# Reordering VectorE's and GpSimd's work in the first steps of a four-layer kernel

## The diff under test

Five things change. The statistics of quad 0 stand ahead of the reciprocals of the smoothing row. The statistics and roots of quads 2 and 3 move from ahead of the loop to steps 1 and 4, and normalising these quads from steps 0 and 2 to steps 2 and 5. GpSimd's lower part of the first context piece moves behind the centring of the first half of the weights, and that of the second piece ahead of the root of quad 1. The mean of the weights is had by a product with a constant tile instead of with an immediate number. GpSimd fills that tile at the start.

```diff
+        mean = sb("mean", [128, 4])
...
-                v.tensor_scalar(m, m, 1.0 / 128, None, ALU.mult).then_inc(s_wmean, 1)
+                v.tensor_tensor(m, m, mean[:, 0:n], ALU.mult).then_inc(s_wmean, 1)
...
+            dve_variances(v, 0)
             v.wait_ge(s_sr, 16)
             v.reciprocal(SRR, SR).then_inc(*vs.up())
             v.wait_ge(*vs.at())
             v.tensor_tensor(SRR[:, 128:256], SRR[:, 128:256], SR[:, 0:128], ALU.mult).then_inc(s_sc, 1)
-            dve_variances(v, 0)
             dve_normalised(v, 0)
...
-            dve_variances(v, 2)
-            dve_variances(v, 3)
             for n in range(N + 9):
...
-                if n in (0, 2):
-                    dve_normalised(v, 2 + n // 2)
+                if n in (1, 4):
+                    dve_variances(v, 2 + n // 4)
+                if n in (2, 5):
+                    dve_normalised(v, 2 + n // 5)
...
         def pool_attention_0(p):
+            p.memset(mean[:], 1.0 / 128).then_inc(*ps.up())
...
             pool_quad_root(p, 0)
+            pool_first_weights_centre(p, 0)
             pool_context(p, 0)
-            pool_first_weights_centre(p, 0)
             pool_first_weights_centre(p, 1)
...
                 if k == 3:
+                    pool_context(p, 1)
                     pool_quad_root(p, 1)
-                    pool_context(p, 1)
-            pool_quad_root(p, 2)
-            pool_quad_root(p, 3)
             for n in range(N + 9):
...
+                if n in (1, 4):
+                    pool_quad_root(p, 2 + n // 4)
                 if n == 1:
                     pool_weights_proj(p, 0)
```

## What the kernel has to compute

```
def _ln(x, w, b):
    mu = jnp.mean(x, axis=-1, keepdims=True)
    var = jnp.mean(jnp.square(x - mu), axis=-1, keepdims=True)
    return (x - mu) * jax.lax.rsqrt(var + EPS) * w + b
...
ln_out = _ln(hidden_states, ln_w, ln_b)
q = _fp8_linear_pertensor(ln_out, wq, wq_scale, q_in_scale).reshape(b, s, g, hpg, d)
q = _ln(q, qln_w, qln_b)
...
kvx = jnp.einsum('bsi,oi->bso', cond, w_kv_x)
...
cat = jnp.concatenate([core, xout], axis=-1)
catq = _div_clamp_fp8(cat, proj_smooth)
return jnp.einsum('bsi,oi->bso', catq, wproj) * (proj_in_scale * proj_w_scale)
```

## Where the time went without the edit

| what | value |
|---|---|
| time, median of 3 runs | 1309.68 us (1309.32 to 1312.75) |
| time of the profiled execution | 1310.19 us |
| span of the profiled execution | 1308.5 us |
| TensorE matmul busy | 1229.1 us, 94% |
| VectorE busy | 1102.6 us, 84% |
| ScalarE busy | 982.4 us, 75% |
| GpSimd busy | 706.2 us, 54% |
| chain of waits, by engine | TensorE 72%, VectorE 14%, GpSimd 3%, DMA 3% |

### One profiled run, no edit

One profiled execution on the slowest core, in us unless ns is written; L12 is line 12 of the kernel. 1 busy time (PEld: TensorE's weight loads), 2 busy tenths in 40 slices (PEclk: granted clock), 3 DMA queues, 4 the chain that ended last, 5 costly groups with the idle time before them and its releaser, 6 DMA issues.

```text
span 1308.5 us, 28707 instructions
## 1 busy us (share of the span) xinstructions
PE 1229.1 (94%) x10612; PEld 1082.2 (83%) x10612; DVE 1102.6 (84%) x2220; ACT 982.4 (75%) x2186; POOL 706.2 (54%) x614
## 2 busy tenths in 40 slices
PE   1678999999999999999999999999999999997998
PEld 1568899999999999999999999987877555555998
DVE  8989979999989999988999998996677778876654
ACT  5799888789998789897788998765443466673875
POOL 5667555647556556655655644434210356564685
PEclk9889999999999999999999999999999999998999
DMA  4222232231222322223221110212096623135762
GB/s 150 83 65 78 98 93 76 77 81 46 70 79 73 92 69 62 69 62 85 72 88 41 34 39 26 67 48 79 20 158 148 134 47 75 47 103 188 258 229 77
DMA packets 117513, 114.02 MB, mean 87 GB/s; under 512 B 12411, under 2 KB 102491, under 8 KB 116768
## 3 DMA queue, kind: packets, MB, share of 16 engines
q1 hardware_dynamic: 115152, 106.11, 29.2%
q0 software_dynamic: 2048, 6.05, 1.3%
q10 hardware_dynamic: 176, 0.04, 0.0%
HBM read 80.20 MB, written 32.00 MB: 86 GB/s over the span
## 4 chain that ended last, share of the span: by engine, by line
PE 72%; DVE 14%; POOL 3%; issue 3%; ACT 3%; DMA 3%; SPq 1%; POOLq 0%; DVEq 0%; ACTq 0%
PE PC L599 7%; PE PO L581 7%; PE SS L565 7%; PE B L542 5%; PE PA L498 4%; PE PA L500 4%; PE B L1319 3%; PE B L1852 2%; PE PO L1300 2%; PE PC L589 2%; PE PA L510 2%; PE PA L512 2%; PE PA L511 2%; PE B L555 2%; PE SS L568 2%
## 5 line engine op out<-in xcount | busy, mean ns | idle before, releaser
L1093 POOL TENSOR_TENSOR RB<-YS,M 128x512 bf16<-128x512 f32 x128 | 162.7, 1271 | 305.7 <-DVE YS L928 305.7
L718 ACT ACTIVATE QT<-B,sm 128x256 f32<-128x256 f32 x256 | 132.0, 573 | 41.9 <-PE B L542 41.8
L498 PE MATMUL PA<-WH,XQ 128*128 128x256 f32 x512 | 139.9, 305 | 17.9 <-DVE WL L874 13.3
L1088 POOL TENSOR_TENSOR yy<-vv,half 128x14 f32<-128x14 f32 (+1 forms) x64 | 147.9, 2310 | 5.3
L565 PE MATMUL SS<-QT,KT 128*128 128x256 f32 x512 | 131.7, 380 | 1.3 <-DVE mx L878 1.3
L500 PE MATMUL PA<-WL,XQ 128*128 128x256 f32 x512 | 129.4, 285 | 0.0
L898 DVE TENSOR_TENSOR QN<-QN,yy 128x512 f32<-128x512 f32 x128 | 128.3, 1002 | 1.2 <-POOL yy L1088 1.2
L741 ACT ACTIVATE PPP<-SS 128x512 f32<-128x512 f32 x128 | 77.8, 608 | 66.5 <-PE SS L568 66.4
L890 DVE TENSOR_REDUCE vv<-SQ 128x7 f32<-128x896 f32 (+1 forms) x128 | 120.7, 943 | 0.8 <-ACT SQ L764 0.8
L498 PEld LDWEIGHTS PA<-WH,XQ 128*128 128x128 f32 x512 | 98.3, 192 | 19.1 <-DVE WL L874 13.7
L542 PE MATMUL B<-identf,QN 128*128 128x128 f32 x768 | 105.7, 274 | 2.4 <-ACT LNT L673 1.0
(11 more groups left out here) (369 smaller groups left out, 4141.3 us busy)
## 6 DMA issues: line engine op xcount, KB each, us to landing
W<-in_w SPq DMA_DIRECT2D x16, 1024.0 KB
XK<-xk_d SPq DMA_DIRECT2D x24, 512.0 KB, 4.3
V<-v_d SPq DMA_DIRECT2D x112, 64.0 KB
v_d<-VST SPq DMA_DIRECT2D x48, 128.0 KB, 2.7
Q<-qsc SPq DMA_DIRECT2D x8, 768.0 KB, 7.8
WR<-in_wprojT SPq DMA_DIRECT2D x16, 256.0 KB, 3.0
xk_d<-XK SPq DMA_DIRECT2D x8, 512.0 KB, 3.9
kt_d<-KT SPq DMA_DIRECT2D x64, 64.0 KB, 1.7
```

Of the source, the lines that this page charges most:

```text
L498: pe.matmul(PA[:, 256 * k:256 * k + 256], XQ[:, k, c, bs], wh[:, c, 256 * k:256 * k + 256], start=c == 0, stop=False)
L718: a.activation(QT[i % 2][:, o:o + 256], B1[:, o:o + 256], ACT.Identity, bias=col(n + "b"), scale=col(n + "w"))
L1088: p.tensor_tensor(yy[j % 2][:, :, 0:n], v_, half[:, 0:2 * n].rearrange("p (h k) -> p h k", h=2), ALU.pow).then_inc(s_rstd, 1)
L1093: p.tensor_tensor(RB[i % 2][:], YS[:], M[:], ALU.subtract).then_inc(s_rb, 1)
```

## Expected

VectorE bounds the fill, TensorE the full loop. Order (0.5 to 1.5 us), statistics (2 to 4) and product (0 to 0.5) were summed as 1309.7 - 3.4 = 1306.3 us, 8 in 10 between 1303.2 and 1309.6.

## Measured

About level: a run takes 0.3% less time than it did.

The changed kernel takes 1306.5 us in the median of 21 runs (1304.09 to 1309.64), the kernel before 1310.55 us in 21 runs beside them (1306.92 to 1314.87). The ratio is 0.997, with a 95% interval of 0.9962 to 0.9978: about 4 us faster.

The account below looks back on a forecast made before the run.

Parts of the forecast that it names:

- Its way to slower: Late smoothing row and GpSimd's step 1 root wait lose 3 us against 1 gained: 1311.5 us; slower by over 0.3%: 0.05.
- A shorter fill shows at the end nearly one for one: Whole kernel: VectorE bounds the fill, TensorE the full loop, so time cut from the fill shows almost fully at the end.
- 0.5 to 1.5 us from the order ahead of the loop: Ahead of the loop: filled gap and undisturbed normalising give 1.5 us; the late smoothing row leaves perhaps 0.5 to 1.5 us.
- VectorE's wait for the root of quad 0: Ahead of the loop: VectorE's 1.24 us gap can take most of the 1.74 us reciprocal.
- The smoothing row: Ahead of the loop: it leaves about 1.8 us later, and GpSimd needs it back from memory.
- 2 to 4 us net from the statistics of quads 2 and 3: Ahead of the loop: some 3.8 us leaves the chain; 1.9 us and a 1.1 us root return in step 1.
- how far ScalarE lets VectorE come forward: Ahead of the loop: ScalarE limits how much of the moved statistics' some 3.8 us comes forward; no separate size given.
- The statistics of quad 3 cost nothing: In the loop: these statistics fall in a stretch that ScalarE bounds and should cost nothing.
- 0 to 0.5 us from the product for the mean: In each group: the product saves some VectorE time, off TensorE's path, worth 0 to 0.5 us.

Follow-up runs that it names:

- the second: The changed kernel, unedited, measured once more beside the kernel before: 1305.74 us against 1311.02 us, ratio 0.996.

## Review

### Why the prediction was right, and where it was not

The forecast was 1306.3 us and the kernel took 1306.5 us. **The cause of the gain is a shorter fill ahead of step 4 of the loop:** from VectorE's first product after the small operands have landed to its row sum in step 4 the kernel before needs 61.57 us, the change 58.00 and 57.99 us in two executions. Of the 3.6 us, the new order ahead of the loop gives 2.40 us when it is made alone, and the statistics of quads 2 and 3 (the third and fourth group of four token blocks) moved into the loop give 0.86 us alone; 0.3 us shows only with both. In time, each of these two parts alone made the kernel about 0.2% faster (1308.12 and 1308.13 us against 1311.02 us; ratios 0.9984, interval 0.9974 to 0.9994, and 0.9981, interval 0.997 to 0.9992); which of them is worth more at the end isn't settled by the times.

That the two times agree to 0.2 us is in part luck. The forecast took 3.4 us off a median of three runs, 1309.7 us; in 21 runs the kernel before took 1310.55 us and the gain was 4.05 us. The middles of the prediction's three terms add up to 4.25 us, and it does not say how 3.4 came of them. (Its way to slower, 3 us lost against 1 gained, gives 1311.7 us and not 1311.5.)

- *A shorter fill shows at the end nearly one for one, since TensorE bounds the full loop.* Right in kind. TensorE is busy 269.38 of 270 us in the full loop after the change too. With idle products added to both versions, so that TensorE's granted clock was 0.96 in both between 60 and 100 us, the change was 3.47 us ahead at the row sum of step 4, 3.77 us at the last of the 128 row sums, 2.58 us at the end of the two traces and 2.52 us in the medians. Behind that last row sum the eight traces take 440.1 to 442.1 us, so what became of the last microsecond is open.
- *0.5 to 1.5 us from the order ahead of the loop.* Too small; this term was mis-sized. VectorE's wait for the root of quad 0 was filled and normalising that quad was undisturbed, as told: VectorE got to its next instruction 2.35 us sooner. The smoothing row left 1.85 us later, as told too, and 1.43 us of the gain was left at VectorE's first lower part of the weights. What the sum left out is GpSimd's second context part. Placed ahead of the root of quad 1, it no longer runs beside VectorE's rounding, nor holds up GpSimd's roundings until VectorE normalises; these two took 0.98 and 1.66 us instead of 1.64 and 1.95: 0.95 us more, 2.40 us together.
- *2 to 4 us net from the statistics of quads 2 and 3.* Too large by the fill: alone they gave 0.86 us at step 4, and GpSimd's context part started 0.85 us earlier. The step that failed is how far ScalarE lets VectorE come forward. Of 3.8 us taken away, VectorE spent 1.72 us in new waits for ScalarE, and the statistics and root in step 1 came back as foreseen. This term was too large and the one before too small, and the two errors nearly cancelled: 3.4 us forecast, 3.6 us found at step 4. That is luck. The whole kernel with the statistics alone was nevertheless 2.89 us faster (interval 1.0 to 3.9). Its trace gains 1.40 us more from the row sum of step 4 to that of step 9. Of the two traces only that of the kernel before has a wait of ScalarE for TensorE there, 1.40 us at 90.83 us, and its granted clock was 0.85 against 1.00 between 80 and 90 us. One trace of each does not show whether this wait comes more often in the kernel before.
- *The statistics of quad 3 cost nothing, as ScalarE bounds that stretch.* Right, by the pair with the idle products. ScalarE is busy 40.00 of 40 us from 60 to 100 us in both and takes 43.58 us from its squares of one block to those five blocks later, 43.65 us before. On VectorE the statistics made their step 0.15 us longer. Normalising quad 3, which the prediction did not mention, moved to step 5 and took 2.26 us there, and VectorE's row sums came 0.96 us later by step 9, but that was slack of VectorE and not time of the kernel.
- *0 to 0.5 us from the product for the mean.* Right: with the product alone 1310.75 us against 1311.02, and the instruction's median went from 419 to 412 ns. It still takes 0.70 and 0.73 us beside GpSimd's subtraction, as the form with a number took 0.72 us. The Trainium skill (SBUF — State Buffer, Who interferes with whom) says that a VectorE instruction with two SBUF inputs contends with a GpSimd instruction that reads SBUF; by that page the swap could not free the two engines of each other, and the trace agrees.

What the prediction did not have is TensorE's clock in the fill. The same changed kernel took 47.73 us from the row sum of step 4 to that of step 9 at a granted clock of 0.80 (60 to 100 us), and 45.00 us at 0.92: 2.73 us between two executions, as much as a part of the change is worth. In the first trace the granted clock went from 1.00 to 0.50 while TensorE was idle for 4.40 us ahead of the transposes of quad 2, and stayed there until 68 us; behind an idle stretch of 2.35 us it was 0.53 from 76 to 78 us, where the other execution, behind 2.16 us, had 1.00. ScalarE waited 3.5 us for TensorE between 60 and 100 us in the first, and 0.34 us in the other. The Trainium skill (TensorE: Matmul & The Clock Gate, What's actually happening) says that the throttled clock is the default state, that activity releases it, and that the monitor runs free of the kernel's start; the trace agrees in the two levels, and the two executions differ as by that page they may.

What stays open: the times differ by 4.05 us in the first set (interval 2.9 to 5.0 us) and by 5.28 us in the second, with the idle products by 2.52 us. The 1.5 us or more between them is not shown to be the clock, since the added products take their own time in TensorE's queue. One more difference of 1.5 us stands in the traces between 215 and 265 us, where GpSimd waits for a load of weights near 230 us and TensorE idles three times behind it. GpSimd's wait was 1.84 us before (TensorE idle 1.15 us), 1.70 us with the product alone, 0.66 and 0.48 us in the two traces of the change (TensorE not idle), 0.45 with the statistics alone and 0.82 with the order ahead of the loop alone. With the idle products it was 2.15 us in the change and 2.31 us in the kernel before, with TensorE idle 1.50 and 1.61 us. So the change does not remove this wait by itself, and that both kernels had it there would fit their smaller gap; with one trace of each this is not shown.

### What to carry to other kernels

An instruction that moves takes its followers with it, and one engine's marks do not tell what that costs: here the normalising behind the statistics put VectorE's row sums 0.96 us back, and ScalarE, which set the pace, did not lose any of it (43.58 against 43.65 us). So read a loss on the engine that bounds the stretch. Before crediting an engine with work taken off it, ask which engine feeds it next; 3.8 us taken from VectorE ahead of the loop gave about 1 us, because it then waited 1.7 us for ScalarE and half of the work came back in step 1. And compare two traces from a mark to a mark, not by their spans: here the spans differed by 0.6 us, the medians by 4.05, and the marks by 3.57.

### What the runs showed of the hardware

Where GpSimd and VectorE work side by side, an instruction can take much longer: four tiles normalised took 1.36 us alone and 2.33 us beside GpSimd's subtraction, and in step 5 2.26 us, again beside a subtraction on GpSimd. Keeping such pairs apart was worth about as much here as the wait that was filled (0.97 us on the first quad, against 1.24 us of waiting).

A hundred small products that nobody reads, put into TensorE's idle stretches, raised the granted clock between 60 and 100 us to 0.96 (0.80 to 0.92 without them in five executions with other parts of the change, 0.87 before). The kernel before became slightly faster with them (0.9988, 0.9979 to 0.9997), and its times spread over 3.1 us in 11 runs (1308.26 to 1311.33) instead of 5.1 us in 17 (1308.4 to 1313.53). The changed kernel did not become faster (1306.31 us, against 1306.5 and 1305.74 without them).
